# Two more PSUM banks and an own order of work in the last slots of a fused gated-recurrence and ternary-FFN kernel

## What was changed

From slot 128 on, each engine runs a stage order of its own (`tail`). Every second FFN tile from item 116 on goes to bank Z with its own sum column, and every second transposed y from item 121 on goes to bank H; TensorE then waits for the release of the tile two before and not of the one before. The loop and the slots before 128 keep their order.

```diff
...
         return isinstance(k, int) and k >= WIDE
+    def f_tail(k):
+        return isinstance(k, int) and k >= N + FF
+    def y_tail(k):
+        return isinstance(k, int) and k >= N + YT
...
         junk = sb("squares_out", [P, 2, D], BF16)
-        y_sum = sb("y_sums", [P, 2, 1], F32)
+        y_sum = sb("y_sums", [P, 3, 1], F32)
         fn = sb("ffn_normed", [P, D], F32)
...
+        def f_bank(k):
+            return pZ if f_tail(k) and (k - N - FF) % 2 else pF
+        def f_sum(k):
+            return y_sum[:, 2, :] if f_tail(k) and (k - N - FF) % 2 else y_sum[:, 1, :]
+        def y_bank(k):
+            return pH if y_tail(k) and (k - N - YT) % 2 else pY
         def x_tile(k):
...
-        def run(eng, slot, ahead=None):
+        def run(eng, slot, tail, ahead=None):
...
             for s in range(LOOP1, LAST + 1):
-                slot(s, s % BODY)
+                (tail if s >= N else slot)(s, s % BODY)
...
                 gp.wait_ge(f_ready, k + 1)
-                gp.tensor_tensor(mv[:, b % 2, 3, 0:1], y_sum[:, 1, :], per_row[:, :], ALU.mult).then_inc(mean_f, 1)
+                gp.tensor_tensor(mv[:, b % 2, 3, 0:1], f_sum(k), per_row[:, :], ALU.mult).then_inc(mean_f, 1)
...
-            run(gp, slot)
+            def tail(s, j):
+                if active(s + TB) and not wide(s + TB):
+                    butterfly_1(s + TB)
+                    butterfly_2(s + TB)
+                if in_batch(s):
+                    ffn_eps(s, j)
+                if active(s + FA):
+                    ffn_mean(s + FA, j + FA - LF)
+                if in_batch(s):
+                    rstds(s, j)
+                if active(s + TM):
+                    t_mean(s + TM, j + TM - LT)
+            run(gp, slot, tail)
...
                 act.wait_ge(mean_f, k + 1)
-                nc.scalar.activation(junk[:, 1, :], pF[:, :], ACT.Square, bias=mv[:, bj % 2, 3, 0:1], scale=-1.0,
+                nc.scalar.activation(junk[:, 1, :], f_bank(k)[:, :], ACT.Square, bias=mv[:, bj % 2, 3, 0:1], scale=-1.0,
                                      accum_out=mv[:, bj % 2, 3, 1:2]).then_inc(var_f, 1)
...
                     act.wait_ge(out_ready, k)
-                nc.scalar.activation(fn[:, :], pF[:, :], ACT.Identity,
+                nc.scalar.activation(fn[:, :], f_bank(k)[:, :], ACT.Identity,
                                      bias=nb[:, bj, 3:4], scale=rs[:, bj, 3:4]).then_inc(fn_ready, 1)
...
-            run(act, slot, ahead)
+            def tail(s, j):
+                if active(s + QV):
+                    levels(s + QV, (j + QV) % BODY)
+                if active(s + TN):
+                    norm_t(s + TN, s + TN - LT, (j + TN - LT) % BODY)
+                if active(s + FN):
+                    norm_ffn(s + FN, s + FN - LF, (j + FN - LF) % BODY)
+                if active(s + TV):
+                    t_spread(s + TV, j + TV - LT)
+                if active(s + FV):
+                    ffn_spread(s + FV, j + FV - LF)
+                if active(s + TH):
+                    t_hi(s + TH, (j + TH) % BODY)
+                if active(s + QT):
+                    levels_transposed(s + QT, (j + QT) % BODY)
+                if active(s + GL):
+                    gate_sigmoid(s + GL, (j + GL) % BODY)
+            run(act, slot, tail, ahead)
...
                 ve_.wait_ge(f_ps, k + 1)
-                v.scalar_tensor_tensor(pF[:, :], pF[:, :], 1.0, w_row[:, :], ALU.mult, ALU.mult,
-                                       accum_out=y_sum[:, 1, :]).then_inc(f_ready, 1)
+                if f_tail(k):
+                    ve_.wait_ge(mean_f, k - 1)
+                v.scalar_tensor_tensor(f_bank(k)[:, :], f_bank(k)[:, :], 1.0, w_row[:, :], ALU.mult, ALU.mult,
+                                       accum_out=f_sum(k)).then_inc(f_ready, 1)
...
                 ve_.wait_ge(mv_ready, b - STATS0 + 1)
-                v.bn_stats(st[:, 1, :], pY[:, :]).then_inc(stat_y, 1)
+                v.bn_stats(st[:, 1, :], y_bank(k)[:, :]).then_inc(stat_y, 1)
...
                 ve_.wait_ge(rs_ready, b - STATS0 + 1)
-                v.scalar_tensor_tensor(x_tile(k), pY[:, :], rs[:, bj, 1:2], x_tile(k),
+                v.scalar_tensor_tensor(x_tile(k), y_bank(k)[:, :], rs[:, bj, 1:2], x_tile(k),
                                        ALU.mult, ALU.add, accum_out=y_sum[:, 0, :]).then_inc(t_ready, 1)
...
-            run(ve_, slot, ahead)
+            def tail(s, j):
+                if in_batch(s):
+                    batch(s, j)
+                if active(s + SC):
+                    scan(s + SC, (j + SC) % BODY // NB, (j + SC) % NB)
+                if active(s + QM):
+                    levels_max(s + QM)
+                    levels_scale(s + QM)
+                    levels_inverse(s + QM, (j + QM) % BODY)
+                if active(s + TL):
+                    t_lo(s + TL, (j + TL) % BODY)
+                if active(s + Y):
+                    gated(s + Y, (j + Y) % BODY)
+                if active(s + SL):
+                    state_lo(s + SL, (j + SL) % BODY)
+                if active(s + T):
+                    t_sum(s + T, s + T - LY, (j + T - LY) % BODY)
+                if active(s + FM):
+                    ffn(s + FM)
+                if active(s + YS):
+                    y_stats(s + YS, s)
+                if active(s + SUM):
+                    last_sum(s + SUM)
+            run(ve_, slot, tail, ahead)
...
                     pe.wait_ge(qT_ready, k + 1)
-                    if after(k, 1):
+                    if f_tail(k - 1):
+                        pe.wait_ge(a_ready, N)
+                        pe.wait_ge(fn_ready, k - 1)
+                    elif after(k, 1):
                         pe.wait_ge(fn_ready, k)
                     for b in range(NB):
-                        last = nc.tensor.matmul(pF[:, :], qT[:, p, b * P:(b + 1) * P], tern[:, b, :],
+                        last = nc.tensor.matmul(f_bank(k)[:, :], qT[:, p, b * P:(b + 1) * P], tern[:, b, :],
                                                 start=b == 0, stop=b == NB - 1)
...
                     pe.wait_ge(y_ready, chunk_end(k, kj))
-                    if after(k, 1):
+                    if y_tail(k - 1):
+                        pe.wait_ge(h_ready, N)
+                        pe.wait_ge(t_ready, k - 1)
+                    elif after(k, 1):
                         pe.wait_ge(t_ready, k)
                     for b in range(NB):
-                        last = nc.tensor.transpose(pY[:, b * P:(b + 1) * P],
+                        last = nc.tensor.transpose(y_bank(k)[:, b * P:(b + 1) * P],
                                                    yb[:, c, b, i * P:(i + 1) * P], ident[:, :])
...
-            run(pe, slot, ahead)
+            def tail(s, j):
+                hadamard_product(s, j)
+                gate_product(s + GT, (j + GT) % BODY, slice(8, 12))
+                ffn(s, j)
+                y_transposed(s, j)
+                levels_transposed(s)
+                gate_product(s + G, (j + G) % BODY, slice(0, 8))
+                t_transposed(s, j)
+            run(pe, slot, tail, ahead)
```

## What the kernel has to compute

```python
def attn(x):                                    # 512 -> 512
    z = sigmoid(x @ W_z + b_z)                  # fast and slow halves
    h = scan(1 - z, z * (x @ W_h + b_h))        # h[t] = (1-z[t]) h[t-1] + z[t] h~[t]
    return sigmoid(h @ W_g + b_g) * h

def ffn(x):
    xq = quantize(x @ Hadamard)                 # 4 bits, scale from absmax of each row
    return xq @ ternary(weight).T

t   = x + layernorm(attn(layernorm(x)))
out = t + layernorm(ffn(layernorm(t)))
```

## The kernel as it stood

| | |
|---|---|
| median of three runs | 1369.76 us |
| profiled execution | 1364.44 us, span 1362.6 us |
| granted TensorE clock, mean | 0.994 |
| TensorE / DVE / ACT / POOL busy | 94 / 84 / 81 / 56 % of the span |
| 1240 to 1260 us: TensorE / ACT busy | 20.00 / 15.27 us of 20, clock 1.00 |
| 1280 to 1300 us | 16.69 / 14.13 us of 20, clock 1.00 |
| 1300 to 1320 us | 13.59 / 14.25 us of 20, clock 1.00 |
| 1320 to 1340 us | 13.12 / 14.01 us of 20, clock 0.91 |
| 1340 to 1363 us | 7.94 / 7.97 us of 23, clock 0.71 |
| TensorE's wait for ffn_normed ahead of the ternary product, slots 128 to 141 | 25.7 us in 13 waits |

### Its profile

How to read it: one execution, slowest core, us unless ns; L and a number is a source line. 1 busy time by engine, 2 the same in 40 slices (tenths; PEclk the granted TensorE clock), 3 DMA queues, 4 the chain that set the end, 5 groups by cost and what they waited for, 6 DMA issues and landing times. The chain is left out here.

```text
span 1362.6 us, 28004 instructions
## 1 busy us (share of the span) xinstructions
PE 1286.2 (94%) x7253; PEld 658.6 (48%) x7253; DVE 1145.0 (84%) x2656; ACT 1108.4 (81%) x1950; POOL 764.2 (56%) x1910
## 2 busy tenths in 40 slices
PE   1899999999999999999999999999999999999864
PEld 0345554555455555455555555555555455555432
DVE  5777888888888888888888888888888889887773
ACT  4556888888888888888888888888888888887674
POOL 3324655566565656566666656565656565656443
PEclk9999999999999999999999999999999999999997
DMA  8533244554544444444434444544454543332111
GB/s 223 158 69 78 55 95 100 114 112 101 123 100 89 104 117 106 112 111 111 106 82 117 103 120 101 123 101 98 93 123 100 119 105 86 76 87 54 55 39 47
DMA packets 298778, 136.73 MB, mean 100 GB/s; under 512 B 262492, under 2 KB 264936, under 8 KB 298728
## 3 DMA queue, kind: packets, MB, share of 16 engines
q1 hardware_dynamic: 295104, 131.64, 41.4%
q10 hardware_dynamic: 3624, 4.53, 1.0%
HBM read 38.08 MB, written 33.55 MB: 53 GB/s over the span
## 5 line engine op out<-in xcount | busy, mean ns | idle before, releaser
L945 PE MATMUL bankZ<-xT,wz_hi 128*128 128x512 f16 x1024 | 306.0, 381 | 20.2 <-DMA xT<-x_split 18.6
L945 PE MATMUL bankH<-xT,wh_hi 128*128 128x512 f16 x1024 | 304.6, 379 | 2.8 <-DVE h_scaled L836 2.8
L398 POOL TENSOR_TENSOR butterfly<-tn 128x256 f32<-128x256 f32 x118 | 85.7, 726 | 271.2 <-ACT tn L551 271.2
L501 ACT ACTIVATE bankG<-bankG,raw_biases,inverse_scales 128x512 f32<-128x512 f32 x128 | 96.2, 751 | 145.5 <-PE bankG L945 145.5
L945 PE MATMUL bankZ<-xT,wz_lo 128*128 128x512 f16 x512 | 194.6, 380 | 0.0
L945 PE MATMUL bankH<-xT,wh_lo 128*128 128x512 f16 x512 | 194.0, 379 | 0.0
L945 PE MATMUL bankG<-h_hi,wg_hi 128*128 128x512 f16 x512 | 194.0, 379 | 0.0
L945 PE MATMUL bankG<-h_lo,wg_hi 128*128 128x512 f16 x512 | 194.0, 379 | 0.0
L945 PE MATMUL bankG<-h_hi,wg_lo 128*128 128x512 f16 x512 | 194.0, 379 | 0.0
L945 PEld LDWEIGHTS bankZ<-xT,wz_hi 128*128 128x128 f16 x1024 | 98.2, 98 | 147.8 <-DMA xT<-x_split 20.3
L760 DVE SCALAR_TENSOR_TENSOR bankF<-bankF,w_row 128x512 f32<-128x512 f32 x128 | 89.5, 700 | 88.2 <-PE bankF L961 88.2
(11 more groups left out here) (150 smaller groups left out, 2995.1 us busy)
## 6 DMA issues: line engine op xcount, KB each, us to landing
x_ring<-in_x SPq DMA_DIRECT2D x32, 1024.0 KB, 6.0
out_dram<-x_ring SPq DMA_DIRECT2D x128, 256.0 KB, 2.5
xT<-x_split SPq DMA_TRANSPOSE x128, 3.1
tT<-t_split SPq DMA_TRANSPOSE x118, 3.0
raw_g<-in_W_g ACTq DMA_DIRECT2D x1, 1024.0 KB, 10.0
x_ring<-in_weight ACTq DMA_DIRECT2D x1, 1024.0 KB, 5.7
y<-in_W_zf ACTq DMA_DIRECT2D x1, 512.0 KB, 7.1
y<-in_W_zs ACTq DMA_DIRECT2D x1, 512.0 KB, 8.1
```

What stands on the lines that cost most here:

```text
L398: gp.tensor_tensor(u1[:, 0:D // 2], lo, hi, ALU.add)
L501: nc.scalar.activation(pG[:, :], pG[:, :], ACT.Sigmoid, bias=raw_b[:, 2, b:b + 1], scale=inv[:, 2, b:b + 1]).then_inc(gate_ready, 1)
L945: last = nc.tensor.matmul(ps[:, :], *operands[n], start=n == 0, stop=n == 3 * NB - 1)
```

## Expected

Two loops through the engines, no full engine, were taken to pace the last 14 slots; 3 x 1.1 + 5 x 0.7 + 1.5 + 2 = 10.3 us off gave 1359.5 us, range 1354 to 1366 in 8 of 10 cases.

## Timing with the edit

Faster: a run takes 1.3% less time than it did.

| | before | after |
|---|---|---|
| median of the timed runs | 1370.42 us (4 runs, 1368.92 to 1375.22) | 1351.95 us (4 runs, 1349.43 to 1354.84) |
| ratio | | 0.9874, 95% interval 0.9853 to 0.9895 |
| span of the profiled execution | 1362.6 us | 1350.7 us |

The interval of the ratio stands for 14 to 20 us; the two profiled executions lie 11.9 us apart.

A forecast was written before the change was run, and what follows sets the result against it.

The forecast's parts named there:

- The rstd loop: Drain, slots 133 to 135: ACT's chain closed by POOL's rstd sets 6.16 us; moving the levels out brings 5.4 us.
- The second loop, through bank K: Drain slots: product, absmax, scale, inverse, levels, normalised t, transpose, next product take 5.2 us, just below the first loop.
- Bank H: Second bank for transposed y in the drain: alone it brings nothing, as y wasn't the last wait.
- Gate slots: Drain slots where the gate product still runs: 8.07 us each, 6.7 us of TensorE work; 1.1 us off each of three.
- The middle slots: Drain slots between the gate product's end and the last t: 0.7 us off each of five, from 6.16 to 5.4.
- Slots with no t left: Slots 137 to 139, where no t is left: faster drain gives 1.5 us.
- The end, with the last ternary product: End of the kernel: last ternary product waited 3.41 us for bank F; about 2 us of that return.
- the lower clock as the way to a slower end: Drain: TensorE idles more, gets the lower clock; second loop some 6.8 us, end 1376 us; slower by over 0.5%: 0.06.

## Afterwards

### Why the prediction was wrong in its size and right in its direction

The prediction was 1359.5 us, with 1354 to 1366 as its range, from 10.3 us taken off the median of before; measured were 1351.95 us, by the ratio 17 us less than before. The drain, from slot 127 to the end, went from 97.2 to 84.6 us in the two traces. Below, the gate slots are 129 to 131, where the gate product still runs, and the middle slots are 132 to 136.

The main cause of the 17 us (ratio 0.9874) is the new order of the engines on top of the two banks, and neither part does it by itself: the banks with the old orders gave 0.9952, the new orders with the old banks 1.0211. The orders take the levels out of the loop that paces the drain, and the banks take away the waits that these orders would otherwise cause on TensorE.

**The rstd loop, right in kind, 0.2 us too long.** The prediction said that ffn_normed, the normalised t, the levels and the spreads (the sums of squares of t and of the FFN tile) on ACT, closed by POOL's rstd, pace the middle slots at 6.16 us, and that moving the levels into ACT's 1.37 us of waiting brings 5.4. The slots take 5.20 us, 0.96 us less where at most 0.78 was put down to the levels. The rest is DVE's order: before, the levels waited for the inverse, which stood behind the last sum, and started 0.93 us behind the normalised t; with the inverse ahead of the last sum they started 0.70 us behind it, also where ACT kept its old order, whose slots were 5.87 us. That is read from the traces; no run changed DVE's order alone. With ACT's order put back alone, all else of the change kept, the kernel went from 0.9874 to 0.996 of the time before, about 12 us, and ACT again waited 1.38 us for POOL in each middle slot. The second loop, through bank K (Hadamard product, absmax, inverse, levels, normalised t, its transpose, next product), was put at 5.2 us and measured 5.08: the 5.20 us of the slot less the 0.12 us that the normalised t waited for rstd behind the levels.

**Bank H, a term put at nothing, wrong.** The prediction said "Bank H alone brings nothing: y wasn't the last wait". That was read from the profile of before, in the order of before. In the new order the transposed y stands ahead of the transposed levels and of t's transpose in TensorE's queue, and with one bank it waits for t_sum of the same slot, 1.32 us in the middle and 1.52 us with the gate product. With bank H taken out alone the kernel took 1358.15 us, ratio 0.993; by the ratios the bank is worth 0.56% or 7.7 us, by the traces of the drain 4.4 us (89.05 against 84.62 us). Without it the time lies within the range, which is luck: the 5.4 us a slot was forecast for the change with the bank in, so this sentence did not make the sum low. The middle slots without it took 5.54 us.

TensorE takes its products in the order of the program: in the kernel with the orders alone every transpose and product of a slot behind the ternary one came after TensorE's wait for ffn_normed, 3.44 us in the middle. By the Trainium skill, PSUM — Partial Sum Buffer, section Engine vs sequencer instructions, "MATMULs start and complete in program order"; the trace of that kernel agrees: in its 13 such waits, 44.2 us in all, no later transpose or product started.

**The sum, too small in most terms: the step by which the time was missed.** The sum was 10.3 us; the two traces differ by 12.6 in the drain. Gate slots: 3.3 expected, 4.1 measured; the prediction read 6.7 us of work there and the slots came to 6.69, but from 8.07 us it took off only 1.1. The middle slots were the term most mis-sized: 3.5 expected, 5.4 measured, for the slots came to 5.20 and not 5.4, and one slot of before, 6.70 us long at the lower clock, became 5.20 too. Slots with no t left: 1.5 expected, 2.8 measured. The end, with the last ternary product: 2 expected, 1.5 measured. Its wait did fall by the 2 us, from 3.41 to 1.43; from its start to the end of the span it took 10.1 us where it was 9.6. Entry (slots 127 and 128): nothing expected, 1.2 us lost, for TensorE waits 3.5 us in slot 128 for ffn_normed, which the new order puts third while the item still shares bank F, and the clock falls to 0.83 behind that wait.

**The clock, counted on one side only.** The prediction had the lower clock as the way to a slower end. That end came in the kernel with the new orders alone (1398.55 us, granted clock 0.79 to 0.84); in the whole change the middle slots went the other way. The four traces in which ACT keeps its old order (two of the kernel before, the banks alone, ACT's order put back) each have one or two middle slots of 6.4 to 7.6 us among others of 5.7 to 6.2, with a granted clock of 0.90 or 0.91 in the 20 us around them; the three with bank Z and ACT's new order have none, their middle slots lie within 0.8 us of each other and the clock from 1290 to 1330 us is 1.00. These three have the lower clock at the entry instead, 0.80 to 0.83 from 1270 to 1280 us, and over the whole drain the mean granted clock is 0.92 in the first trace of before and 0.92 after: between these two traces it did not rise on the whole. A second trace of the unchanged kernel, of an execution of the usual length (1369.94 us), lost 3.2 us more in its drain than the first, at a mean clock of 0.88, so against it the drain shrinks by 15.8 us, near the timed 17. The first trace was of an execution of 1364.4 us, under every timed run beside it, and the sum of its rows was taken off the median of 1369.76. So of the 7 us between the 10.3 forecast and the 17 timed, by these traces 2.3 are terms sized too small, 3.2 are the longer drain of a usual execution, which the rows of a short one did not show, and 1.6 lie ahead of the drain, where the change does nothing (slot 127's levels at 1267.71 us in the second trace of before, at 1266.08 after). What the lower level costs can be read from the Hadamard products: with ACT's old order they started 0.43 us apart at the lower clock (1316.85, 1317.28, 1317.70) and 0.21 to 0.22 at the upper.

By the Trainium skill, TensorE: Matmul & The Clock Gate, section "Wait — 56ns, not 53.3ns?", products of 512 columns start 426.7 ns apart at 1.2 GHz and 215.7 ns at 2.4 GHz; these traces agree, with 0.43 and 0.22 us.

**What stays open.** Why the clock stayed up in the middle slots was not isolated: busy TensorE time alone does not tell the kernels apart, for ACT's old order had 14.65 of 20 us busy at 0.91 and the kernel with TensorE in its old order 13.69 at 1.00. The start of the drain itself moves by up to 3.8 us from one execution to the next (1265.39 to 1269.18 us over the eight traces, of several kernels; 1265.39 and 1267.71 us in the two of the kernel before), and it is not known how much of the 17 us that is. Why the slots with no t left gained 2.8 us and not 1.5 was not taken apart, and bank Z was not taken out by itself. ACT's new order can't be run with DVE in its old one: there the last sum, which waits for ffn_normed, stands ahead of the inverse, for which the levels wait, and ffn_normed stands behind the levels on ACT, so the two engines would wait for each other.

### What to carry to other kernels

A bank that nobody waits for in the old order may be the last wait in the new one: walk the new order of each queue and ask of each entry what it waits for and who stands behind it. Where several engines pace each other, find the loop that closes over one slot, take out of it what belongs to another loop and put it where the engine waits; then look at the next loop, which here was only 0.12 us shorter. A small operation behind a long one on an engine that isn't full can still be in that loop: the inverse on DVE cost 0.23 us a slot. Before a sum of rows is taken off a median, see whether the profiled execution is as long as the timed ones.

### What the runs showed of the hardware

The new orders with the old banks cost 29 us, where the loop at the upper clock would have cost, as an estimate from the slots of 7.29 and 6.16 us, about 1.1 us in each of the five middle slots. TensorE waited about 3.0 to 4.6 us in a slot for ffn_normed, and the granted clock was 0.79 to 0.84 from 1290 to 1350 us; four of the five middle slots then took 8.95 to 10.17 us, the one at the upper clock 7.29. In the kernel before the same waits were 1.6 to 2.5 us from 1280 to 1320 us and the clock there was 1.00. The wait and the lower clock add up, so an order that is a little too slow became much too slow; that the longer waits brought the lower clock is what these figures suggest and no run isolates.
